# Expert gate weights brought to all partitions by DMA instead of by TensorE

## The chip, the cores and the metric

The kernel runs on the eight cores of one Trainium2 chip. Each core computes four of the thirty-two sequences from start to end; the cores do not exchange data. The metric is the time of one execution on the device, in microseconds, of the slowest core. Engines are named as in the profile: PE (TensorE, matmuls), PEld (its weight loads), DVE (VectorE), ACT (ScalarE), POOL (GpSimd), SP (SyncE, which here only issues DMAs).

## What is computed

An audio tower of one layer: a convolution with batch norm, a causal attention over 8 heads, and a feed-forward layer of eight experts. The change touches only the last part:

```python
gate_logits = relu(xf @ gw1 + gb1) @ gw2 + gb2
gate_weights = softmax(gate_logits)
top_w, top_idx = top_k(gate_weights, 2)
top_w = softmax(top_w)
combine = zeros((T, 8)).at[arange(T)[:, None], top_idx].add(top_w)
for e in range(8):
    h = gelu(xf @ we1[e] + be1[e])
    out = out + combine[:, e:e+1] * (h @ we2[e] + be2[e])
```

## The kernel before, in words

Every engine runs a list of steps in an order written out by hand; semaphores make a step wait for steps of other engines. A core's 1,008 tokens (four batches of 252) lie along the free dimension, features along the partitions. In the feed-forward stage the tokens are cut into two chunks of 504 (c = 0, 1), and a unit n (0 to 15) is one expert on one chunk: n // 8 is the chunk, expert(n) the expert.

For a chunk, `gate_centre`, `gate_square`, `gate_eps`, `gate_rstd` and `gate_norm` normalise, `gate_t` transposes, `gate_high` and `gate_low` split the result into a high and a low part (xh, xl), `gate` and `logits` make the gate's logits, and the 24 small DVE steps of `router` find the two largest and their weights. Step 21 leaves the weights in rt[2] (126 tokens x 4 tiles x 8 experts); steps 22 and 23 split them into cat. `combine_t` (PE) transposes cat, `combine_out` (ACT) copies it to comb_t: experts on the partitions, tokens along the free dimension.

For a unit n:
- `up(n)` (PE) is 2 x 3 matmuls of 504 columns (three products of high and low parts) into two PSUM banks,
- `gelu(n)` (ACT) is two activations into act_f, a ring of 8 tiles,
- `spread(n)` (PE) is one matmul of comb_t with a tile of ones and zeros (pick). It leaves the weight of unit n's expert for each token on all 128 partitions, in PSUM,
- `weigh(n)` (DVE) multiplies both halves of act_f with it, in place,
- for the units 2 to 13 `rounded(n)` (ACT) makes act_hi, and `low(n)` makes act_lo as the difference of act_f and act_hi: on POOL for n = 4, 6, 8, 10, otherwise on DVE,
- `down(n)` (PE) adds the second product to the chunk's output bank: 2 x 3 matmuls, or 2 full fp32 ones for the units 0, 1, 14 and 15.

`finish(c)` (DVE) adds the residual and SP stores the result. spread(n) of the first chunk has a single PSUM bank, so it waits for weigh(n - 1); the second chunk has two. gelu(n) waits for down(n - 8); act_hi is a ring of three, so rounded waits for the down three such units back. Ahead of this stage the attention of the last two batches (z = 3 and z - 1: `score_t`, `values`, `values_t`, `normed_t`, `output` on PE, with `values_out`, `feat_out` on ACT and `normalise`, `residual` on DVE) is interleaved with the gate of chunk 0. `keep_warm(k, bank)` issues k matmuls on idle data. In the profile's lines `up`, `gate` and the six-matmul `down` share the helper `three` (L1081 to L1083); their operands tell them apart (xh: up; gw: gate; act_hi: down).

Of the kernel before, what the change touches and what calls it, by code (L numbers as in the profile page):

```python
# [6 lines left out]
F32 = mybir.dt.float32  # L7
# [44 lines left out]
ON_POOL = (4, 6, 8, 10)  # L52
MASKED = B - 2
ON_DVE = tuple(n for n in THIRDS if n not in ON_POOL)

# [39 lines left out]
def build(nc, A, out):  # L95
    ctx = ExitStack()
    with ctx:
# [40 lines left out]
        bias_row = sb("bias_row", [TILE, 2 * D + 2 * ROT])  # L138
        hs_hi = sb("hs_hi", [D, N_TOK], F32R)
        hs_lo = sb("hs_lo", [D, N_TOK], F32R)  # L140
        sums = sb("sums", [TILE, 3, 2 * B])
# [92 lines left out]
        def score_t_bank(b, k):  # L234
# [11 lines left out]
         s_ct, s_ct_out, s_bc, s_up, s_gelu, s_down, s_weighed, s_rounded, s_low, s_low_pool, s_w2split, s_total, s_out0, s_out1, s_wsplit,  # L246
         s_gsplit, s_picked, s_be2, s_cell, s_blank) = (sem(n) for n in (
            "s_conv_in s_pack s_token s_masks s_ffn_in s_pick s_raw1 s_raw2 s_pool_c s_idle s_rowsum s_wide s_prepared s_prep s_fold s_fold_hi "
# [4 lines left out]
            "s_ct s_ct_out s_bc s_up s_gelu s_down s_weighed s_rounded s_low s_low_pool s_w2split s_total s_out0 s_out1 s_wsplit "  # L253
            "s_gsplit s_picked s_be2 s_cell s_blank").split())
        s_frames = [sem(f"s_frames{k}") for k in range(len(FRAME_PARTS))]
# [13 lines left out]
        def chunk(x, c):  # L269
            return x[:, c * CH:c * CH + CH]  # L270

        block = ctx.enter_context(nc.Block())

        @block.sync
        def _(sp):

            at = 0
            for n, s_part_in in zip(FRAME_PARTS, s_frames):
                cols = slice(at * PART_COLS, min((at + n) * PART_COLS, B_ALL * T))
                sp.dma_start(frames[:, cols], A["frames"][:, cols]).then_inc(s_part_in, 16)  # L280
                at += n
                if at == PACK_BEHIND:
                    sp.dma_start(pack[:, :], A["pack"]).then_inc(s_pack, 16)
            sp.dma_start(pick_raw[:, :, :], A["pick"]).then_inc(s_pick, 16)
            sp.dma_start(token_pack[:, :], A["token_pack"]).then_inc(s_token, 16)
            sp.dma_start(masks[:, :, :], A["masks"]).then_inc(s_masks, 16)
            sp.dma_start(w1_raw[:, :], A["we1"]).then_inc(s_raw1, 16)
            sp.dma_start(w2[:, :], A["we2"]).then_inc(s_raw2, 16)
            sp.dma_start(ffn_pack[:, :], A["ffn_pack"]).then_inc(s_ffn_in, 16)


            for b in range(B):
                p = b % 2
                sp.wait_ge(s_mt_out, b + 1)
                for half in range(2):
                    row = SLOT * half + STACK
                    sp.dma_start(stack[b % 3][row:row + 1, 0, :, :].bitcast(F32),
                                 neg_max_t[p][4 * half:4 * half + 4, :].bitcast(F32)).then_inc(s_m_dma[p], 16)

            for c in range(N_CH):  # L300
                halves = 1 + c // (N_CH - 1)
                for k in range(halves):
                    cols = slice(k * CH // halves, (k + 1) * CH // halves)
                    sp.wait_ge(s_total, 1 + c + k)
                    sp.dma_start(chunk(out, c)[:, cols], total[c][:, cols]).then_inc(s_out[c], 16)
            for c in range(N_CH):
                sp.wait_ge(s_out[c], 16 * (1 + c // (N_CH - 1)))
# [150 lines left out]
        def _(act):  # L458
# [181 lines left out]
            exp(z, 1)  # L640
            values_out(z - 1)
            gate_high(0)
            exp(z, 2)
            exp(z, 3)
            gate_relu(0)
            exp(z, 4)
            exp(z, 5)
            feat_out(z - 1)
            router_exp(0)
            act.activation(warm[:, 0:1], cell[0:TILE, 0:1], ACT.Gelu)  # L650
            gelu(0)
            router_tanh(0)
            values_out(z)
            gelu(1)
            gelu(2)
            combine_out(0)
            feat_out(z)
            gelu(3)
            gelu(4)
            gate_square(1)  # L660
            gelu(5)
            gelu(6)
            rounded(2)
            gate_high(1)
            gelu(7)
            rounded(3)
# [3 lines left out]
            router_exp(1)  # L670
            gelu(9)
            rounded(5)
            router_tanh(1)
            gelu(10)
            gelu(11)
            rounded(6)
            combine_out(1)
            rounded(7)
            gelu(12)
            rounded(8)  # L680
            rounded(9)
            gelu(13)
            rounded(10)
# [7 lines left out]
        def _(dve):  # L691
# [301 lines left out]
            def weigh(n):  # L993

                p = n % ACTS
                dve.wait_ge(s_gelu, 2 * n + 2)
                dve.wait_ge(s_bc, n + 1)
                share = bank(spread_bank(n), D, CH).rearrange("p (a b) -> p a b", a=1).to_broadcast([D, 2, CH])
                both = act_f[p][:, :, :]
                V.tensor_tensor(both, both, share, ALU.mult).then_inc(s_weighed, 1)  # L1000

# [28 lines left out]
            gate_norm(0)  # L1030
            gate_low(0)
            normalise(z - 1)
            router(0, range(R_EXP))
            router(0, range(R_EXP, R_DIFF))
            residual(z - 1)
            router(0, range(R_DIFF, R_DIFF + 4))
            router(0, range(R_DIFF + 4, R_END))
# [10 lines left out]
            weigh(4)  # L1048
            low(2)
            low(3)  # L1050
            router(1, range(R_EXP))
            weigh(5)
            weigh(6)
            router(1, range(R_EXP, R_DIFF))
            router(1, range(R_DIFF, R_DIFF + 4))
            low(5)
            router(1, range(R_DIFF + 4, R_END))
            weigh(7)
            weigh(8)
            weigh(9)  # L1060
            low(7)
            weigh(10)
# [6 lines left out]
            low(13)  # L1069
            weigh(14)  # L1070
            weigh(15)
            finish(0)
            finish(1)

        @block.tensor
        def _(pe):
# [238 lines left out]
            def combine_t(c):  # L1315
# [4 lines left out]
                last.then_inc(s_ct, 1)  # L1320

            def up(n):
                c, e = n // EXPERTS, expert(n)
# [9 lines left out]
            def spread(n):  # L1333
# [109 lines left out]
            keep_warm(4, M1)  # L1443
            score_t(z, 0)
            values(z - 1)
            gate_t(0)
            score_t(z, 1)
            values_t(z - 1)
            score_t(z, 2)
            keep_warm(1, G[1])  # L1450
            gate(0)
            up(0)
            logits(0)
            normed_t(z - 1)
            up(1)
            output(z - 1)
            values(z)
            up(2)
            values_t(z)
            up(3)  # L1460
            combine_t(0)
            normed_t(z)
            up(4)
            output(z)
            spread(0)
            bias(0)
            up(5)
            gate_centre(1)
            spread(1)
            down(0)  # L1470
            spread(2)
            up(6)
            up(7)
            spread(3)
            gate_t(1)
            down(1)
            spread(4)
            gate(1)
            up(8)
            logits(1)  # L1480
            spread(5)
            down(2)
            down(3)
            spread(6)
            up(9)
            up(10)
            spread(7)
            down(4)
            up(11)
            up(12)  # L1490
            down(5)
            combine_t(1)
            up(13)
            spread(8)
            spread(9)
            bias(1)
            down(6)
            up(14)
            spread(10)
            spread(11)  # L1500
            down(7)
            spread(12)
            down(8)
            up(15)
            spread(13)
            down(9)
            down(10)
            down(11)
            spread(14)
            spread(15)  # L1510
            down(12)
# [65 lines left out]
```

## Time and profile before

| what | us |
|---|---|
| median of 3 runs (lowest, highest) | 157.06 (156.9, 157.4) |
| the profiled execution's own time | 156.89 |
| span of its slowest core, first to last instruction | 155.1 |
| spans of the eight cores | 154.6 to 155.1 |
| busy: PE / DVE / ACT / POOL | 144.3 / 100.5 / 88.2 / 50.3 |

The profile is of one execution, on its slowest core. Starts in a timeline are microseconds from the first instruction. Matmuls are pipelined and their recorded durations overlap, so the time a matmul takes from PE is the distance from its start to the next one's. A granted clock of 1.00 holds in every stretch of this run.

### The profile page before, as it was taken

To read this page: it belongs to the slowest core of one execution; us is meant where nothing else is said; L and a number is where in the kernel's file an instruction comes from. 1 tells how busy PE (TensorE), PEld (TensorE's weight loads), DVE (VectorE), ACT (ScalarE), POOL (GpSimd) and SP (SyncE) were. 2 spreads that over 40 slices of the span, in tenths; PEclk is the share of its full clock that TensorE was granted. 3 is DMA by queue.
4 is the path that set the end of the run, shared out by engine and by line. 5 is a ranking of instruction groups with operands and counts; after the bars stand their busy time and mean duration, and the time that the engine had idled before them with its cause. 6 is when DMAs were issued, how large, how long until landed. Compare 5 with 4: busy or idle time off the path is not lost.

```text
span 155.1 us, 2414 instructions; the slowest of 8 cores (154.6 to 155.1 us)
## 1 busy us (share of the span) xinstructions
PE 144.3 (93%) x843; PEld 97.0 (63%) x849; DVE 100.5 (65%) x238; ACT 88.2 (57%) x162; POOL 50.3 (32%) x88
## 2 busy tenths in 40 slices
PE   6987999889997999899899999999999999999990
PEld 1322446457664666668566568787768888768840
DVE  4006878667789658779555332825779683999931
ACT  3152864523556217647535857975889596948500
POOL 7204503575619929433300200000206106482000
PEclk9999999999999999999999999999999999999999
DMA  4999996000000000000000000000000000000011
GB/s 138 198 297 305 319 329 251 5 4 4 0 0 2 0 6 0 0 6 0 2 4 0 2 0 0 6 0 0 0 0 0 4 0 2 0 0 4 0 67 67
DMA packets 2548, 7.85 MB, mean 51 GB/s; under 512 B 444, under 2 KB 1240, under 8 KB 2280
## 3 DMA queue, kind: packets, MB, share of 16 engines
q1 hardware_dynamic: 2392, 7.62, 16.2%
q8 instruction: 7, 0.11, 0.3%
q10 hardware_dynamic: 144, 0.07, 0.2%
q14 instruction: 5, 0.04, 0.1%
HBM read 7.14 MB, written 0.52 MB: 49 GB/s over the span
## 4 chain that ended last, share of the span: by engine, by line
PE 76%; DMA 8%; DVE 7%; POOL 2%; issue 2%; ACT 2%; SPq 1%; DVEq 0%
PE ps L1081 10%; PE ps L1083 9%; PE ps L1082 9%; DMA frames<-in_frames_dram 8%; PE ps L1112 8%; PE ps L1124 5%; PE ps L1370 4%; PE ps L1165 3%; PE ps L1260 3%; POOL act_lo L451 2%; DVE neg_max L833 2%; PE ps L1340 2%; PE ps L1198 2%; PE ps L1227 2%; PE ps L1236 2%
## 5 line engine op out<-in xcount | busy, mean ns | idle before, releaser
L1112 PE MATMUL ps<-idle 128*128 128x512 bf16 x79 | 22.4, 402 | 1.6 <-DVE idle L707 1.3
L1000 DVE TENSOR_TENSOR act_f<-act_f,ps 128x1008 f32<-128x1008 f32 x16 | 18.9, 1200 | 7.3 <-PE ps L1340 7.3
L616 ACT ACTIVATE act_f<-ps,ffn_pack 128x504 f32<-128x504 f32 x32 | 19.7, 682 | 0.6 <-PE ps L1083 0.6
L1124 PE MATMUL ps<-frames,conv_in 128*128 128x504 f32 x32 | 15.9, 630 | 2.2 <-DMA frames<-in_frames_dram 1.8
L451 POOL TENSOR_TENSOR act_lo<-act_f,act_hi 128x1008 fp32r<-128x1008 f32 x4 | 11.5, 2881 | 18.9 <-ACT act_hi L625 18.9
L833 DVE TENSOR_REDUCE neg_max<-ps 126x2 f32<-126x504 f32 (+1 forms) x24 | 15.1, 676 | 2.7 <-PE ps L1201 2.0
L1112 PEld LDWEIGHTS ps<-idle 128*128 128x128 bf16 x85 | 8.1, 104 | 10.6 <-issue 4.1
L625 ACT ACTIVATE act_hi<-act_f 128x1008 fp32r<-128x1008 f32 x12 | 12.6, 1051 | 3.4 <-DVE act_f L1000 1.8
L536 ACT ACTIVATE p<-ps 126x504 f32<-126x504 f32 x24 | 12.8, 585 | 2.4 <-PE ps L1224 0.9
L469 ACT ACTIVATE relu_other<-ps,conv_in 128x504 f32<-128x504 f32 x14 | 9.3, 678 | 6.4 <-PE ps L1124 4.8
L1081 PE MATMUL ps<-xh,w_hi 128*128 128x504 f32 x32 | 12.9, 403 | 0.0
L1083 PE MATMUL ps<-xh,w_lo 128*128 128x504 f32 x32 | 12.5, 390 | 0.0
L1082 PE MATMUL ps<-xl,w_hi 128*128 128x504 f32 x32 | 12.4, 389 | 0.0
L404 POOL TENSOR_TENSOR st<-st,half 126x4 f32<-126x4 f32 x2 | 2.1, 1032 | 30.8 <-DVE st L854 30.8
L1124 PEld LDWEIGHTS ps<-frames,conv_in 128*128 128x128 f32 x32 | 5.9, 197 | 9.6 <-DMA frames<-in_frames_dram 4.1
L1006 DVE TENSOR_TENSOR act_lo<-act_f,act_hi 128x1008 fp32r<-128x1008 f32 x8 | 10.3, 1300 | 0.5 <-ACT act_hi L625 0.4
L723 DVE BATCH_NORM_STATS2 bn<-relu_other 128x6 f32<-128x504 f32 x14 | 9.0, 676 | 1.8 <-ACT relu_other L469 1.8
L1081 PE MATMUL ps<-act_hi,w_hi 128*128 128x504 f32 x24 | 9.5, 396 | 0.3 <-POOL act_lo L451 0.3
L1082 PE MATMUL ps<-act_lo,w_hi 128*128 128x504 f32 x24 | 9.4, 391 | 0.0
L1083 PE MATMUL ps<-act_hi,w_lo 128*128 128x504 f32 x24 | 9.4, 391 | 0.0
L1165 PE MATMUL ps<-eye_r,slots 126*128 126x126 f32 x64 | 9.2, 284 | 0.1
L1165 PEld LDWEIGHTS ps<-eye_r,slots 126*128 126x128 f32 x64 | 8.1, 191 | 1.1 <-issue 0.5
(232 smaller groups left out, 295.4 us busy)
## 6 DMA issues: line engine op xcount, KB each, us to landing
frames<-in_frames_dram SPq DMA_DIRECT2D x3, 768.0 KB, 12.5
w_raw<-in_we_dram SPq DMA_DIRECT2D x1, 1024.0 KB, 17.9
w<-in_we_dram SPq DMA_DIRECT2D x1, 1024.0 KB, 19.7
frames<-in_frames_dram SPq DMA_DIRECT2D x1, 704.0 KB, 16.1
frames<-in_frames_dram SPq DMA_DIRECT2D x2, 256.0 KB, 3.5
frames<-in_frames_dram SPq DMA_DIRECT2D x1, 512.0 KB, 6.9
pack<-in_pack_dram SPq DMA_DIRECT2D x1, 493.0 KB, 10.3
out_dram<-total SPq DMA_DIRECT2D x1, 252.0 KB, 2.1
```

Of the source, the lines that this page charges most:

```text
L451: pool.tensor_tensor(act_lo[n % ACTS][:, :, :], act_f[n % ACTS][:, :, :], act_hi[k % HIGHS][:, :, :].bitcast(F32), ALU.subtract).then_inc( ...
L536: act.activation(dst, src, ACT.Exp, scale=SCALE).then_inc(s_exp, 1)
L616: act.activation(act_f[p][:, half, :], bank(UP + 2 * (n % 2) + half, D, CH), ACT.Gelu, bias=be1[:, 2 * e + half:2 * e + half + 1]).then_in ...
L625: act.activation(act_hi[k % HIGHS][:, :, :], act_f[n % ACTS][:, :, :], ACT.Identity)\
L833: V.tensor_reduce(dst, src, AX.X, ALU.max, negate=True).then_inc(s_max, 1)
L1000: V.tensor_tensor(both, both, share, ALU.mult).then_inc(s_weighed, 1)
L1081: mm(dst, w_hi, x_hi, start=first, stop=False)
L1082: mm(dst, w_hi, x_lo, start=False, stop=False)
L1083: return mm(dst, w_lo, x_hi, start=False, stop=last)
L1112: mm(bank(k, 128, 512), idle[:, 0:128], idle[:, :], start=True, stop=True)
L1124: mm(bank(c % 4, D, CH), conv_w, chunk(frames, c), start=True, stop=True).then_inc(s_conv, 1)
L1165: last = mm(bank(TR + t, D, TILE, j * TILE), src, eye_r[:, :], start=True, stop=True)
```

## The change

The weights of twelve units (n % 8 at least 2, the list SHARED) no longer come from `spread`. PE transposes rt[2] once a chunk (`shares_t`), ACT copies the 32 x 126 result to rows_t (`shares_out`), SP stores it in four DMAs to a scratch in DRAM (`store_shares`), waits until they have landed, and loads the row of each unit's expert to all 128 partitions of one of four SBUF tiles (`load_share`). `weigh(n)` reads that tile in place of PSUM. The units 0, 1, 8 and 9 keep `spread`. The order of the steps on PE, ACT and DVE is written anew. The tiles share and rows_t take the memory of hs_hi and hs_lo, last read in the attention stage.

```diff
+SHARED = tuple(n for n in range(UNITS) if n % EXPERTS >= 2)
+SHARES = 4
...
 SP
+            def store_shares(c):
+                sp.wait_ge(s_rows_out, c + 1)
+                for t in range(CT):
+                    sp.dma_start(scratch[c, :, t * TILE:(t + 1) * TILE], rows_t[t * EXPERTS:(t + 1) * EXPERTS, :])\
+                        .then_inc(s_scratch, 16)
+
+            def load_share(n):
+                i = SHARED.index(n)
+                sp.wait_ge(s_scratch, 16 * CT * (n // EXPERTS + 1))
+                if i >= SHARES:
+                    sp.wait_ge(s_weighed, SHARED[i - SHARES] + 1)
+                sp.dma_start(share[i % SHARES][:, :], scratch[n // EXPERTS, expert(n):expert(n) + 1, :].to_broadcast([D, CH]))\
+                    .then_inc(s_share[i % SHARES], 16)
+
+            for c in range(N_CH):
+                store_shares(c)
+                for n in SHARED[6 * c:6 * c + 6]:
+                    load_share(n)
...
 ACT
+            def shares_out(c):
+                act.wait_ge(s_rows, c + 1)
+                if c == 1:
+                    act.wait_ge(s_scratch, 16 * CT)
+                act.activation(rows_t[:, :], bank(1 - c, CT * EXPERTS, TILE), ACT.Identity).then_inc(s_rows_out, 1)
...
 DVE weigh(n)
-                dve.wait_ge(s_bc, n + 1)
-                share = bank(spread_bank(n), D, CH).rearrange("p (a b) -> p a b", a=1).to_broadcast([D, 2, CH])
+                if n in SHARED:
+                    i = SHARED.index(n)
+                    dve.wait_ge(s_share[i % SHARES], 16 * (i // SHARES + 1))
+                    weight = share[i % SHARES][:, :]
+                else:
+                    dve.wait_ge(s_bc, 2 * (n // EXPERTS) + n % EXPERTS + 1)
+                    weight = bank(spread_bank(n), D, CH)
...
 PE
+            def shares_t(c):
+
+                pe.wait_ge(s_router, R_END * c + 22)
+                if c == 1:
+                    pe.wait_ge(s_weighed, 2)
+                nc.tensor.transpose(bank(1 - c, CT * EXPERTS, TILE), rt[2][:, :, :].rearrange("p t e -> p (t e)"),
+                                    eye[0:TILE, 0:TILE]).then_inc(s_rows, 1)
...
 PE gate_centre(c)
+                else:
+                    pe.wait_ge(s_rows_out, 1)
 PE spread(n)
-                wait(pe, s_weighed, n - 1 if n > EXPERTS else n)
+                if n == 1:
+                    pe.wait_ge(s_weighed, 1)
+                if n == EXPERTS:
+                    pe.wait_ge(s_rows_out, 2)
```

The new orders, from the last score_t steps on (before them nothing moves):

```
PE   score_t(z,0) score_t(z,1) values(z-1) gate_t(0) score_t(z,2) keep_warm(3) gate(0) up(0) logits(0) values_t(z-1)
     values(z) normed_t(z-1) up(1) output(z-1) up(2) values_t(z) up(3) combine_t(0) normed_t(z) shares_t(0) up(4)
     output(z) spread(0) up(5) gate_centre(1) spread(1) bias(0) up(6) up(7) down(0) gate_t(1) down(1) gate(1) up(8)
     logits(1) up(9) up(10) down(2) down(3) up(11) down(4) up(12) shares_t(1) combine_t(1) down(5) spread(8) spread(9)
     up(13) bias(1) down(6) down(7) up(14) down(8) down(9) up(15) down(10) to down(15)
ACT  ... exp(z,0) exp(z,1) gate_high(0) exp(z,2) to exp(z,5) gate_relu(0) values_out(z-1) router_exp(0) feat_out(z-1)
     gelu(0) values_out(z) router_tanh(0) gelu(1) gelu(2) gelu(3) shares_out(0) feat_out(z) combine_out(0) gelu(4)
     gelu(5) gate_square(1) gelu(6) gelu(7) gate_high(1) rounded(2) rounded(3) gate_relu(1) rounded(4) gelu(8)
     router_exp(1) gelu(9) gelu(10) router_tanh(1) rounded(5) gelu(11) rounded(6) combine_out(1) shares_out(1)
     rounded(7) gelu(12) rounded(8) gelu(13) rounded(9) rounded(10) rounded(11) gelu(14) rounded(12) rounded(13) gelu(15)
DVE  gate_low(0) router(0: 0,1) normalise(z-1) router(0: 2 to 16) residual(z-1) router(0: 17 to 23) normalise(z)
     residual(z) weigh(0) weigh(1) gate_eps(1) weigh(2) gate_rstd(1) gate_norm(1) weigh(3) gate_low(1) weigh(4) low(2)
     weigh(5) router(1: 0,1) low(3) weigh(6) router(1: 2 to 23) low(5) weigh(7) weigh(8) low(7) weigh(9) weigh(10)
     low(9) weigh(11) weigh(12) low(11) weigh(13) low(12) low(13) weigh(14) finish(0) weigh(15) finish(1)
```

Before, PE had a spread(n) ahead of every weigh, keep_warm(1) ahead of gate(0), values(z-1) ahead of gate_t(0), down(5) ahead of combine_t(1); DVE had low(3) ahead of router(1: 0,1) and of weigh(5), low(5) ahead of router(1: 17 to 23), and finish(0) behind weigh(15).

## Rows read from the trace of the kernel before

**Rows 1.** The page's chain of work that ended last, by engine.
```profile
PE 76%; DMA 8%; DVE 7%; POOL 2%; issue 2%; ACT 2%; SPq 1%; DVEq 0%
```

**Rows 2.** Busy us (and instructions) of PE, PEld, DVE, ACT, POOL by stretch.
```profile
105.00:130.00 25.00, 25.00 (x117) 19.51 (x116) 18.79 (x42) 19.05 (x35) 5.53 (x3) 1.00 0.00 1
130.00:152.00 22.00, 21.09 (x84) 15.33 (x83) 16.78 (x16) 12.38 (x16) 7.00 (x3) 1.00 0.03 12
```

**Rows 3.** Waits from 105 to 152: us in total, times, longest.
```profile
DVE act_f L1000 <- PE ps L1340: 7.3, 7, 2.5
```

**Rows 4.** Timeline of PE: start, us, line, operation.
```profile
102.41 0.41 PE L1279 MATMUL ps<-pack,o_tok 126*128 126x126 f32 x2
...
112.50 0.59 PE L1299 MATMUL ps<-pack,xn 126*128 126x126 f32 x4
...
129.42 0.56 PE L1319 MATMUL ps<-eye_r,cat 126*128 126x126 f32 x4
...
138.99 0.40 PE L1081 MATMUL ps<-xh,w_hi 128*128 128x504 f32 x1
...
140.36 0.39 PE L1340 MATMUL ps<-comb_t,pick 128*128 128x504 f32 x1
140.59 0.39 PE L1081 MATMUL ps<-act_hi,w_hi 128*128 128x504 f32 x1
```

**Rows 5.** The chain in order of time: start, us, what.
```profile
148.06 3.39 PE ps L1370 x8
```

**Rows 6.** Timeline of ACT.
```profile
102.61 0.59 ACT L575 ACTIVATE comb_t<-ps 128x504 fp32r<-128x504 f32 x1 [0.85 <-PE ps L1319]
...
107.59 0.28 ACT L552 ACTIVATE sq<-ps 126x128 f32<-126x128 f32 x1 [1.83 <-PE ps L1293]
```

**Rows 7.** Timeline of DVE; in brackets idle time before.
```profile
110.94 0.15 DVE L860 TENSOR_TENSOR st<-st 126x4 f32<-126x4 f32 x1
...
111.52 0.69 DVE L869 TENSOR_TENSOR xn<-ps,st 126x512 f32<-126x512 f32 x1
...
122.38 0.18 DVE L910 TENSOR_REDUCE rs<-rt 126x4 f32<-126x32 f32 x1
...
127.97 0.19 DVE L942 TENSOR_TENSOR cat<-rt,cat 126x32 fp32r<-126x32 f32 x1
...
133.97 1.20 DVE L1006 TENSOR_TENSOR act_lo<-act_f,act_hi 128x1008 fp32r<-128x1008 f32 x1
...
136.49 1.97 DVE L1006 TENSOR_TENSOR act_lo<-act_f,act_hi 128x1008 fp32r<-128x1008 f32 x1
138.39 2.31 DVE L1000 TENSOR_TENSOR act_f<-act_f,ps 128x1008 f32<-128x1008 f32 x2
```

**Rows 8.** Timeline of POOL.
```profile
128.78 2.37 POOL L451 TENSOR_TENSOR act_lo<-act_f,act_hi 128x1008 fp32r<-128x1008 f32 x1 [7.99 <-ACT act_hi L625]
134.10 3.30 POOL L451 TENSOR_TENSOR act_lo<-act_f,act_hi 128x1008 fp32r<-128x1008 f32 x1 [2.94 <-ACT act_hi L625]
```

**Rows 9.** Timeline of DVE and of POOL near 48.5 us.
```profile
48.46 0.82 DVE L815 TENSOR_TENSOR slots<-x_tok,slots 126x288 fp32r<-126x288 f32 x2
...
47.35 0.72 POOL L364 TENSOR_TENSOR w_lo<-w_raw,w_hi 128x256 fp32r<-128x256 f32 x1
...
48.49 1.37 POOL L364 TENSOR_TENSOR w_lo<-w_raw,w_hi 128x256 fp32r<-128x256 f32 x1
```

**Rows 10.** DMA share by slice; SP issues with duration (ns), us to landing.
```profile
DMA  4999996000000000000000000000000000000011
...
frames<-in_frames_dram SPq DMA_DIRECT2D x2, 256.0 KB, 3.5
...
out_dram<-total SPq DMA_DIRECT2D x1, 252.0 KB, 2.1
...
L297 SPq DMA_DIRECT2D stack<-neg_max_t x8: 572/573/692, 55.0 to 85.0; - x8
...
L305 SPq DMA_DIRECT2D out_dram<-total x3: 344/353/431, 148.7 to 152.4; - x3
```

More of the change, by code:

```diff
@@ L138, in build @@
         bias_row = sb("bias_row", [TILE, 2 * D + 2 * ROT])
-        hs_hi = sb("hs_hi", [D, N_TOK], F32R)
-        hs_lo = sb("hs_lo", [D, N_TOK], F32R)
+        with ExitStack() as hs_mem:
+            hs_hi = sb("hs_hi", [D, N_TOK], F32R, hs_mem)
+            hs_lo = sb("hs_lo", [D, N_TOK], F32R, hs_mem)
+        share = [sb(f"share{i}", [D, CH]) for i in range(SHARES)]
+        rows_t = sb("rows_t", [CT * EXPERTS, TILE])
         sums = sb("sums", [TILE, 3, 2 * B])
@@ L246, in build @@
          s_ct, s_ct_out, s_bc, s_up, s_gelu, s_down, s_weighed, s_rounded, s_low, s_low_pool, s_w2split, s_total, s_out0, s_out1, s_wsplit,
-         s_gsplit, s_picked, s_be2, s_cell, s_blank) = (sem(n) for n in (
+         s_gsplit, s_picked, s_rows, s_rows_out, s_scratch, s_be2, s_cell, s_blank) = (sem(n) for n in (
             "s_conv_in s_pack s_token s_masks s_ffn_in s_pick s_raw1 s_raw2 s_pool_c s_idle s_rowsum s_wide s_prepared s_prep s_fold s_fold_hi "
@@ L253, in build @@
             "s_ct s_ct_out s_bc s_up s_gelu s_down s_weighed s_rounded s_low s_low_pool s_w2split s_total s_out0 s_out1 s_wsplit "
-            "s_gsplit s_picked s_be2 s_cell s_blank").split())
+            "s_gsplit s_picked s_rows s_rows_out s_scratch s_be2 s_cell s_blank").split())
+        s_share = [sem(f"s_share{k}") for k in range(SHARES)]
         s_frames = [sem(f"s_frames{k}") for k in range(len(FRAME_PARTS))]
@@ L270, in chunk @@
             return x[:, c * CH:c * CH + CH]
+        scratch = nc.dram_tensor("shares", (N_CH, EXPERTS, CH), F32).ap()
         block = ctx.enter_context(nc.Block())
@@ L640, in _ @@
             exp(z, 1)
-            values_out(z - 1)
             gate_high(0)
@@ L644, in _ @@
             exp(z, 3)
-            gate_relu(0)
             exp(z, 4)
             exp(z, 5)
-            feat_out(z - 1)
+            gate_relu(0)
+            values_out(z - 1)
             router_exp(0)
             act.activation(warm[:, 0:1], cell[0:TILE, 0:1], ACT.Gelu)
+            feat_out(z - 1)
             gelu(0)
+            values_out(z)
             router_tanh(0)
-            values_out(z)
             gelu(1)
             gelu(2)
+            gelu(3)
+            shares_out(0)
+            feat_out(z)
             combine_out(0)
-            feat_out(z)
-            gelu(3)
             gelu(4)
+            gelu(5)
             gate_square(1)
-            gelu(5)
             gelu(6)
+            gelu(7)
+            gate_high(1)
             rounded(2)
-            gate_high(1)
-            gelu(7)
             rounded(3)
@@ L671, in _ @@
             gelu(9)
+            gelu(10)
+            router_tanh(1)
             rounded(5)
-            router_tanh(1)
-            gelu(10)
             gelu(11)
@@ L677, in _ @@
             combine_out(1)
+            shares_out(1)
             rounded(7)
@@ L680, in _ @@
             rounded(8)
+            gelu(13)
             rounded(9)
-            gelu(13)
             rounded(10)
@@ L996, in weigh @@
                 dve.wait_ge(s_gelu, 2 * n + 2)
-                dve.wait_ge(s_bc, n + 1)
-                share = bank(spread_bank(n), D, CH).rearrange("p (a b) -> p a b", a=1).to_broadcast([D, 2, CH])
+                if n in SHARED:
[5 more added lines that the diff above has]
+                    weight = bank(spread_bank(n), D, CH)
                 both = act_f[p][:, :, :]
-                V.tensor_tensor(both, both, share, ALU.mult).then_inc(s_weighed, 1)
+                V.tensor_tensor(both, both, weight.rearrange("p (a b) -> p a b", a=1).to_broadcast([D, 2, CH]), ALU.mult)\
+                    .then_inc(s_weighed, 1)
             def low(n):
@@ L1031, in _ @@
             gate_low(0)
+            router(0, range(R_EXP))
             normalise(z - 1)
-            router(0, range(R_EXP))
             router(0, range(R_EXP, R_DIFF))
+            router(0, range(R_DIFF, R_DIFF + 4))
             residual(z - 1)
-            router(0, range(R_DIFF, R_DIFF + 4))
             router(0, range(R_DIFF + 4, R_END))
@@ L1049, in _ @@
             low(2)
+            weigh(5)
+            router(1, range(R_EXP))
             low(3)
-            router(1, range(R_EXP))
-            weigh(5)
             weigh(6)
@@ L1055, in _ @@
             router(1, range(R_DIFF, R_DIFF + 4))
+            router(1, range(R_DIFF + 4, R_END))
             low(5)
-            router(1, range(R_DIFF + 4, R_END))
             weigh(7)
             weigh(8)
+            low(7)
             weigh(9)
-            low(7)
             weigh(10)
@@ L1070, in _ @@
             weigh(14)
+            finish(0)
             weigh(15)
-            finish(0)
             finish(1)
@@ L1444, in _ @@
             score_t(z, 0)
+            score_t(z, 1)
             values(z - 1)
             gate_t(0)
-            score_t(z, 1)
-            values_t(z - 1)
             score_t(z, 2)
-            keep_warm(1, G[1])
+            keep_warm(3, G[1])
             gate(0)
@@ L1453, in _ @@
             logits(0)
+            values_t(z - 1)
+            values(z)
             normed_t(z - 1)
@@ L1456, in _ @@
             output(z - 1)
-            values(z)
             up(2)
@@ L1462, in _ @@
             normed_t(z)
+            shares_t(0)
             up(4)
@@ L1465, in _ @@
             spread(0)
-            bias(0)
             up(5)
@@ L1469, in _ @@
             spread(1)
-            down(0)
-            spread(2)
+            bias(0)
             up(6)
             up(7)
-            spread(3)
+            down(0)
             gate_t(1)
             down(1)
-            spread(4)
             gate(1)
@@ L1480, in _ @@
             logits(1)
-            spread(5)
+            up(9)
+            up(10)
             down(2)
             down(3)
[L1484 to L1487, printed above, removed]
+            up(11)
             down(4)
-            up(11)
             up(12)
+            shares_t(1)
+            combine_t(1)
             down(5)
-            combine_t(1)
-            up(13)
             spread(8)
             spread(9)
+            up(13)
             bias(1)
             down(6)
+            down(7)
             up(14)
[L1499 to L1502, printed above, removed]
             down(8)
+            down(9)
             up(15)
-            spread(13)
-            down(9)
             down(10)
             down(11)
-            spread(14)
-            spread(15)
             down(12)
```

## The prediction

> **What bounds the kernel now.** I read the chain of waits first. TensorE makes up 76% of it [rows 1]. I then read the stretches one by one: from 105 to 130 us TensorE is busy for all of 25.00 us, and from 130 to 152 us for 21.09 of 22, while VectorE has 18.79 and 16.78 us of work there [rows 2]. So in the expert stage TensorE is full and VectorE is three quarters full. The list of waits says the same from the other side: VectorE waits 7.3 us, in seven places, for the product that spreads a gate weight [rows 3]. Those waits cost nothing today, because the engine waited for is the full one. In the timeline an expert's first product, six matmuls, goes from 138.99 to 140.36, 1.37 us, and a spread product holds its slot from 140.36 to 140.59, 0.23 us [rows 4]. The last matmul, four of the eight of the last two units, ends at 148.06 + 3.39 = 151.45 [rows 5]. What follows it, and the profiled run's 156.89 us, is not touched by the change. Sums are made against 156.89; the median of the runs, 157.06, is 0.17 above it, so a sum on the profiled run may come out that much low.
>
> **What is taken from TensorE.** Twelve spreads go: 12 x 0.23 = -2.76 us. Added are two more warming products (a slot of 0.23 each is the nearest row; +0.46) and two shares_t. The nearest row to those is two transposes from 102.41 that keep TensorE 0.41 [rows 4], so 0.1 to 0.4 each; I take 0.2, +0.4. TensorE's own account is therefore -1.9 us. The moved values, values_t and normed_t of the last batches keep their work and change places with products that were ready anyway. gate(0) waits for gate_low(0), which is some 0.7 us later because gate_t(0) now stands behind a score_t; the values_t that filled the time has moved out and the two warming products fill it. Were they not there, the wait would be as long. I cost these moves at 0 to +0.3 and take 0.
>
> **What is put on the other engines.** A weight now goes PE transpose, ScalarE copy to rows_t, four stores, a wait on the SP queue, one load. The ScalarE copy is nearest to the 0.28 us of a 128-column activation [rows 6]. The queue spends 0.35 to 0.57 us per issue [rows 10], so the fourth store starts 1.05 to 1.7 us after the first. A store lands in about 2.1 us by the 252 KB output. The load, which reads one row 128 times, is not shown: at least the 2.1 us of that output, at most the 3.5 us of 256 KB of frames, which shared the engines with other loads [rows 10]. With 0.15 for wake-ups the chain is 5.3 to 7.5 us; I take 1.4 + 2.0 + 2.3 + 0.15 = 5.85, nearer the lower end, since little else is on the DMA engines then.
>
> It has to be in time twice. First half: shares_t(0) follows combine_t(0), which ended near 102.4 [rows 4] and is 0.5 later now; the copy is done at 103.65, and the first share lands at 109.5. Behind weigh(2) on VectorE stand gate_rstd(1) (0.6) and gate_norm(1) (0.69), and gate_t(1) waits for them; TensorE came to gate_t(1) at 112.50 [rows 4, 7] and comes at 112.50 - 0.46 (two spreads) + 0.7 = 112.7. So weigh(2), 1.2, may start until 110.2: 0.7 us to spare. The loads of units 6 and 7, and of 12 to 15, wait for a ring place freed some 5 us before use; they are hidden by that.
>
> Second half: combine_t(1) stood at 129.42 [rows 4]. Now six spreads (-1.38) and down(5) (-1.37) are no longer ahead of it, and 0.46 + 0.4 is: 127.5, its end 127.95. combine_out, 0.59, and the copy, 0.28 [rows 6], end at 128.9, and the share of unit 10 lands at 134.75. rounded(7) to rounded(10) stand on ScalarE behind that copy; they wait for weighs anyway.
>
> **What the twelve weighs become.** This is the term that decides. A weigh now reads act_f from SBUF and the weight from PSUM; a low reads both inputs from SBUF. In the trace VectorE's low at 136.49 took 1.97 us while GpSimd's low was running (134.10 to 137.40), and that one took 3.30 instead of the 2.37 it has at 128.78 undisturbed, having begun beside VectorE's low of 133.97. The two weighs of 138.39, with an input in PSUM, took 2.31 for two, no longer than elsewhere [rows 7, 8]. So two-SBUF-input work of VectorE and GpSimd's low exclude each other: GpSimd holds VectorE off for up to 2.23 us. After the change the twelve weighs are of the first kind. The Trainium skill says this outright (SBUF — State Buffer, section "Who interferes with whom"): a VectorE instruction with two SBUF inputs and a GpSimd instruction that reads SBUF take the shared port as an exclusive lock, and whoever issues first has it for the whole instruction; the trace's 1.97 and 3.30 agree.
>
> Place by place. GpSimd's low(4) starts at about 117.9, as VectorE ends weigh(5); low(3) waits until 120.1, 1.9 us. low(3) is still done (121.3) before TensorE wants it (121.8), but weigh(6) and the 22 router steps behind it (122.38 to 128.16 less one low, 4.7 us [rows 7]) end at 127.1, just when TensorE comes for combine_t(1). The cover is used up. Then low(6) follows weigh(7), 129.5 to 131.75; low(7) waits for it until 131.75; low(8) follows low(7), 132.9 to 135.15. weigh(10) can start at the later of its share, 134.75, and that port, 135.15.
>
> From there VectorE has no free time: ten weighs and lows at 1.12 (two start 1.12 apart [rows 7]), finish(0), now ahead of weigh(15), 0.6, and once GpSimd's low(10), 2.23. 135.15 + 11.2 + 0.6 + 2.23 = 149.2; down(15), half of 3.39, ends at 151.0, against 151.45 before. In the chain VectorE also waits for act_hi in two places (rounded(11), rounded(13)), 0 to 0.6; I take 0.3. A share late within its bounds adds 0 to 2; I take 0.25 for it. -0.45 + 0.3 + 0.25 = +0.1: **157.0 us**. TensorE's gain is there, but it ends as idle time in front of low parts; VectorE sets the end.
>
> **Rivals.**
> *TensorE stays the bound.* If weighs from SBUF don't exclude GpSimd, or its low(8) and low(10) fall where VectorE waits anyway, the end is TensorE's account: 156.89 - 1.9 = 155.0. For it: VectorE had a quarter free [rows 2]. Against: the 1.97 and 3.30. Without the lock the chain from 134.75 would end 2.6 earlier, under TensorE's end, so the account would hold.
>
> *The shares come late.* Decides when the chain is longer than about 6.3 us. At its upper end of 7.5, weigh(2) starts at 111.15, 0.95 past its limit, and everything behind it shifts by that; unit 10's share then lands at 128.9 + 0.95 + 7.5 = 137.35, the port is free at 136.1: 1.25 more. Together +2.2 - 0.45 + 0.3: 158.9. For it: one row read 128 times by eight cores, which no row shows. Against: the DMA engines have next to nothing to do in that time [rows 10]. By the Trainium skill (DMA: Bandwidth & Descriptors, section "Anatomy of one DMA") a transfer costs about 2.0 us plus its bytes at 436 GB/s; as an estimate the load would take 2.6 and the chain 6.2 us, which is just in time.
>
> *GpSimd is starved.* At 48.49 a GpSimd instruction that took 0.72 just before took 1.37: it waited behind both of two VectorE instructions in a row, 48.46 to 49.28 [rows 9]. If low(10), asked for at 137.6, waits until VectorE stops for rounded(13) at 143.2, then down(10), rounded(13), low(13), two weighs and down(15) follow one another: end at 154.4, **159.8 us**. By the rule of the Trainium skill named above (SBUF — State Buffer, same section) it would go in after one instruction.
>
> **How the numbers follow.** What this kernel's measurement can tell from no change is 0.3%, 0.47 us. Forecast case 0.41 (its own range 156.4 to 157.7), TensorE bound 0.28, shares late 0.22, starved 0.09. Of the forecast case 0.06 lies below 156.6, 0.27 within 0.3%, 0.08 above; of the late shares 0.02 is within. So faster 0.34, same 0.29, slower 0.37. The range 154.8 to 159.2 takes in the bounds of the chain and leaves out the starved case and the ends of the others, some 0.17.
>
> **What would show it.** The PE timeline has four L-lines of spread left and shares_t twice; from 135 us TensorE waits, 2 us in all, for act_lo. VectorE's weighs of 1.2 us stretch where GpSimd's low runs, and those take over 3. The list of waits has VectorE waiting for a DMA (share) ahead of weigh(2) and weigh(10); the longer of these than 0.5 us ahead of weigh(10) means the chain is late. The prediction is wrong if TensorE is as full after 135 us as before (faster), if the loads land in well over 3 us, or if one GpSimd low takes more than 5 us (both slower).

## The result and the profile after

The changed kernel takes 160.34 us (median of 4 runs) against 156.98 for the kernel before beside it: a ratio of 1.0211 [1.0185, 1.0236]. That is 3.3 us above the forecast and 1.1 above its range. The cores, which lay within 0.5 us of each other before, now have spans from 156.3 to 158.7 us. All readings of after are of the slowest one, core 6, unless another is named.

The chain of work that ended last, by engine, answers to [rows 1]:

```profile
PE 65%; DVE 13%; DMA 11%; issue 4%; ACT 2%; SPq 2%; DVEq 0%; ACTq 0%
```

TensorE's share fell from 76 to 65%, VectorE's rose from 7 to 13, DMA's from 8 to 11. The windows (busy PE, PEld, DVE, ACT, POOL, then granted clock, DMA share, GB/s), as in [rows 2]:

```profile
105.00:130.00 25.00, 23.82 (x111) 18.24 (x110) 20.13 (x42) 20.32 (x37) 4.39 (x3) 1.00 0.27 63
130.00:156.00 26.00, 22.13 (x84) 14.98 (x83) 22.87 (x17) 11.86 (x17) 7.54 (x3) 1.00 0.24 71
```

TensorE has idle time in both stretches now: 1.2 us where it had none, and 3.9 in the second, 1.0 of it behind its last matmul. The list of waits (who, for whom: total, times, longest) names some of it:

```profile
ACT act_hi L657 <- DVE act_f L1039: 7.7, 5, 2.8
...
PE ps L1121 <- DVE act_lo L1046: 2.5, 5, 0.6
...
DVE act_f L1039 <- ACT act_f L648: 2.3, 2, 1.9
...
PE ps L1341 <- DVE xn L903: 0.8, 1, 0.8
```

VectorE's 7.3 us behind spread products [rows 3] are gone, and TensorE waits for low parts in their place. The third row has to be read with care: it puts VectorE's wait of 1.9 us down to gelu, yet gelu(2) had long been done. That instruction, weigh(2), also waits for its share, and the DMA is the true releaser. The largest cost stands in no wait list at all. It shows as long durations in VectorE's timeline (undisturbed, one of these takes 1.20):

```profile
111.64 1.21 DVE L1039 TENSOR_TENSOR act_f<-act_f,share 128x1008 f32<-128x1008 f32 x1 [1.88 <-ACT act_f L648]
...
119.68 3.02 DVE L1046 TENSOR_TENSOR act_lo<-act_f,act_hi 128x1008 fp32r<-128x1008 f32 x1
...
128.43 1.20 DVE L1046 TENSOR_TENSOR act_lo<-act_f,act_hi 128x1008 fp32r<-128x1008 f32 x1
129.55 3.37 DVE L1039 TENSOR_TENSOR act_f<-act_f,share 128x1008 f32<-128x1008 f32 x1
...
136.74 2.85 DVE L1039 TENSOR_TENSOR act_f<-act_f,share 128x1008 f32<-128x1008 f32 x1 [0.38 <-ACT act_f L648]
...
140.63 4.49 DVE L1039 TENSOR_TENSOR act_f<-act_f,share 128x1008 f32<-128x1008 f32 x2
```

and beside it GpSimd's, as in [rows 8]:

```profile
118.84 2.80 POOL L477 TENSOR_TENSOR act_lo<-act_f,act_hi 128x1008 fp32r<-128x1008 f32 x1 [7.99 <-ACT act_hi L657]
129.42 2.44 POOL L477 TENSOR_TENSOR act_lo<-act_f,act_hi 128x1008 fp32r<-128x1008 f32 x1 [7.78 <-ACT act_hi L657]
136.15 2.38 POOL L477 TENSOR_TENSOR act_lo<-act_f,act_hi 128x1008 fp32r<-128x1008 f32 x1 [4.29 <-ACT act_hi L657]
140.74 3.31 POOL L477 TENSOR_TENSOR act_lo<-act_f,act_hi 128x1008 fp32r<-128x1008 f32 x1 [2.22 <-ACT act_hi L657]
```

Each long VectorE instruction ends 1.06 or 1.07 us after a GpSimd low ends, about the time of one undisturbed. Over the undisturbed durations (1.20; 2.31 for two) VectorE is held 1.82 + 2.17 + 1.65 + 2.18 = 7.8 us: low(3), weigh(7), weigh(10), and one of weigh(11) and weigh(12). The chain in order of time shows the way of the second half's share, and answers to [rows 5] in its last line:

```profile
129.93 0.26 ACT rows_t L603
130.21 0.28 SPq L310
...
131.21 1.23 DMA shares<-rows_t
132.46 4.18 DMA share<-shares
136.74 1.48 DVE act_f L1039
...
151.59 3.39 PE ps L1423 x8
```

From the end of the copy (130.19) to the landing (136.64) are 6.45 us; in the first half the same way took 7.4. The last matmul ends at 154.98, 3.53 later than before. In TensorE's timeline, two places of [rows 4] and one stall ahead of a low part:

```profile
114.09 0.65 PE L1341 MATMUL ps<-pack,xn 126*128 126x126 f32 x4 [0.81 <-DVE xn L903]
...
128.77 0.64 PE L1361 MATMUL ps<-eye_r,cat 126*128 126x126 f32 x4
...
148.62 0.47 PE L1121 MATMUL ps<-act_hi,w_hi 128*128 128x504 f32 x1 [0.64 <-DVE act_lo L1046]
```

### The profile page after: what moved, and what is told of

Its sections match the earlier page's. It is cut to its first block, busy times and chain, and to the rows that moved or that the text cites. A ratio compares the mean times of both kernels' runs of the same rounds, so it can differ in the third digit from the quotient of the medians.

```text
span 158.7 us, 2418 instructions; the slowest of 8 cores (156.3 to 158.7 us)
## 1 busy us (share of the span) xinstructions
PE 144.5 (91%) x835; PEld 95.3 (60%) x841; DVE 107.3 (68%) x238; ACT 88.7 (56%) x164; POOL 49.7 (31%) x88
## 4 chain that ended last, share of the span: by engine, by line
PE 65%; DVE 13%; DMA 11%; issue 4%; ACT 2%; SPq 2%; DVEq 0%; ACTq 0%
DMA frames<-in_frames_dram 8%; PE ps L1152 8%; PE ps L1121 8%; PE ps L1123 7%; PE ps L1122 7%; PE ps L1164 5%; DVE act_f L1039 4%; PE ps L1205 3%; PE ps L1423 3%; DMA share<-shares 3%; PE ps L1300 2%; DVE act_lo L1046 2%; DVE neg_max L867 2%; PE ps L1238 2%; PE ps L1267 2%
## 5 line engine op out<-in xcount | busy, mean ns | idle before, releaser
L1152 PE MATMUL ps<-idle 128*128 128x512 bf16 x81 | 23.4, 408 | 1.6 <-DVE idle L741 1.3
L1039 DVE TENSOR_TENSOR act_f<-act_f,share 128x1008 f32<-128x1008 f32 x12 | 20.3, 1699 | 2.3 <-ACT act_f L648 2.3
L477 POOL TENSOR_TENSOR act_lo<-act_f,act_hi 128x1008 fp32r<-128x1008 f32 x4 | 10.9, 2731 | 22.3 <-ACT act_hi L657 22.3
L1046 DVE TENSOR_TENSOR act_lo<-act_f,act_hi 128x1008 fp32r<-128x1008 f32 x8 | 11.4, 1429 | 0.0
```

Of the source, the lines that this page charges most:

```text
L1039: V.tensor_tensor(both, both, weight.rearrange("p (a b) -> p a b", a=1).to_broadcast([D, 2, CH]), ALU.mult)\
L1046: V.tensor_tensor(act_lo[n % ACTS][:, :, :], act_f[n % ACTS][:, :, :], act_hi[k % HIGHS][:, :, :].bitcast(F32), ALU.subtract).then_inc(s_l ...
L1152: mm(bank(k, 128, 512), idle[:, 0:128], idle[:, :], start=True, stop=True)
```

## The experiments

Two suspects stand apart in this profile: the port that VectorE and GpSimd exclude each other from, and the shares that land late. The first four kernels, changes to the kernel after, take away each, both, and test one cause of the lateness. The kernel before took 157.56 us beside them. As it took 156.93 to 157.56 in the different groups, what runs of different groups save is compared by their ratios to it.

**Weights from PSUM.** The weigh steps read a PSUM bank that holds other data, so all twelve multiply with wrong weights. The DMAs stay, and so does weigh's wait for them. (To keep that bank free, shares_t writes to another one, and spread(8) waits for weigh(7).)

```diff
-                    weight = share[i % SHARES][:, :]
+                    weight = bank(BC, D, CH)
```

> All stores and loads of the shares and all orders stay as changed, and every weigh still waits for its share; but it multiplies with what spread(1) or spread(8) left in PSUM, so the twelve units get a wrong weight. Only the second operand's memory differs. Port theory (two SBUF inputs on VectorE and GpSimd's low exclude each other): the four stretched instructions of VectorE, 7.9 us of blocking in all, return to 1.2 us each and GpSimd's lows to 2.4; what stays is the late first share; 156.2 us (155.5 to 157). Late-share theory (the loads of 4 to 6 us set the time): 159.5 or more, as the loads are the same. Order theory (the new orders are worse by themselves): 159 or more.

Measured: 157.91 us, 1.003 [0.9997, 1.0063]. Its spans run from 152.3 to 155.9, so the cores differ more than after. VectorE's timeline on the slowest (core 7):

```profile
119.10 2.60 DVE L1046 TENSOR_TENSOR act_lo<-act_f,act_hi 128x1008 fp32r<-128x1008 f32 x1
...
128.54 1.20 DVE L1039 TENSOR_TENSOR act_f<-act_f,ps 128x1008 f32<-128x1008 f32 x1
...
137.60 1.21 DVE L1039 TENSOR_TENSOR act_f<-act_f,ps 128x1008 f32<-128x1008 f32 x1 [3.46 <-DMA share<-shares]
```

weigh(7) takes 1.20 in place of 3.37, with GpSimd's low running beside it: one operand moved to PSUM and the blocking is gone. (low(3), with two operands in SBUF, is still held.) But now weigh(10) waits 3.46 us for its share in the open. The port hid the late share; the time lies between the two theories' figures, because both are at work.

**Shares loaded early.** In place of the twelve loads the four share tiles are loaded once, from an input, after the last projection, so they hold other data and nothing waits for them; weigh reads them in SBUF.

```diff
+            sp.wait_ge(s_proj, B)
+            for i in range(SHARES):
+                sp.dma_start(share[i][:, :], A["we1"][:, i * CH:i * CH + CH]).then_inc(s_share[i], 16)
```

> The four share tiles are loaded once, from an input, right after the last projection; the twelve loads are left out, the stores stay, and weigh reads the tiles in SBUF as changed, so the twelve units get a wrong weight. Nothing can be late. Port theory: the stretched instructions stay (3.0, 3.4, 2.9 and 2 us more in a pair, or the like); only the wait ahead of weigh(2) goes, with gate_t(1)'s stall behind it; 158.3 us (157.8 to 159). Late-share theory: 155 to 156.

Measured: 159.83 us, 1.0152 [1.0127, 1.0177]. By the ratios (1.0211 to 1.0152) only 0.9 us better than after, although no share is late. On its slowest core, 3:

```profile
109.64 1.20 DVE L1034 TENSOR_TENSOR act_f<-act_f,share 128x1008 f32<-128x1008 f32 x1
...
128.58 3.37 DVE L1034 TENSOR_TENSOR act_f<-act_f,share 128x1008 f32<-128x1008 f32 x1
...
139.66 4.49 DVE L1034 TENSOR_TENSOR act_f<-act_f,share 128x1008 f32<-128x1008 f32 x2
```

weigh(2) starts 2 us earlier than after, but weigh(7) and the pair 11 and 12 are held just as long, and weigh(10), whose share is there, takes 3.31 us (from 135.31) in place of 2.85. The late-share theory alone falls (it asked for 155 to 156), and so does the port's sum (158.3).

**Both.** The two edits together (weigh by other data from PSUM, loads early).

> Both edits at once: no late share and no second SBUF input; the twelve units get a wrong weight. What is left of the change is twelve products fewer, two transposes, two warming products and the new orders. Port and late-share theories together: TensorE's own account, 155.0 us (154.6 to 155.6). Order theory: above 157.

Measured: 154.82 us, 0.9825 [0.9802, 0.9848]. Windows of the slowest core, 0:

```profile
105.00:130.00 25.00, 25.00 (x117) 19.52 (x116) 20.43 (x42) 21.18 (x39) 5.26 (x3) 1.00 0.01 2
130.00:150.00 20.00, 19.49 (x79) 14.34 (x77) 15.93 (x16) 11.27 (x15) 5.34 (x3) 1.00 0.04 15
```

TensorE is full again, and the last matmul ends at 149.50. So the new orders cost nothing by themselves, and without the two suspects TensorE's gain comes out: from the ratio 1.0211 to 0.9825 are 6.1 us, the loss of 3.3 and a gain of 2.7 over the kernel before. The two don't add: the port alone removed gives 2.8 (to 1.003), the late shares alone 0.9, both 6.1. Each covers the other.

**Distinct rows.** The loads stay in their places, but read 128 different rows of an input in place of one row of the scratch, so the weights are other data.

```diff
-                sp.dma_start(share[i % SHARES][:, :], scratch[n // EXPERTS, expert(n):expert(n) + 1, :].to_broadcast([D, CH]))\
+                sp.dma_start(share[i % SHARES][:, :], A["we1"][:, (i % SHARES) * CH:(i % SHARES) * CH + CH])\
```

> The loads keep their place, waits, size and number, but read 128 different rows of an input in place of one row 128 times; the twelve units get a wrong weight. If the one row read by all descriptors is what makes a load take 4.2 to 6.1 us, a load lands in 2.1 to 3.5 us and the time falls to that of the run with early shares, 158.3. If not, loads stay at 4 to 6 us and the time at 160.3.

Measured: 160.57 us, 1.0203 [1.0173, 1.0233]; no change. On core 7 the loads land after (lowest, median, highest)

```profile
DMA to landing us min/median/max: 2.9/3.8/5.2
```

against 4.5/5.2/6.3 on the same core of the kernel after. Over the eight cores the medians are 3.8 to 4.6 here and 3.9 to 5.2 after, so one row read 128 times may cost something, but on the slowest cores the first load of the first half is as late as ever: weigh(2) starts at 111.5, after at 111.6. The idea that the row explains the time falls.

The next four undo single steps. The kernel before took 156.93 us beside them.

**Gate first.** On VectorE gate_rstd(1) and gate_norm(1) go ahead of weigh(2).

```diff
-            weigh(2)
             gate_rstd(1)
             gate_norm(1)
+            weigh(2)
```

> VectorE does gate_rstd(1) and gate_norm(1) ahead of weigh(2), so that gate_t(1) no longer stands behind the first share. If the port alone sets the end of the second half (as with the weights loaded early, 159.8), the late first half cost some 0.5 to 1.0 us on the slowest cores and the time is 159.5 (159.2 to 159.9). If the late shares are the main cost, this takes half of them away and the time is 158.5 or less. No change at all (160.3) if the spread between the cores has another cause.

Measured: 159.43 us, 1.0144 [1.0106, 1.0182], and the spans close up to 156.6 to 157.2. So the spread between the cores after was the first half's share, and it cost the slowest core some 0.9 us.

**VectorE first.** GpSimd's low(6) waits for weigh(7).

```diff
+                if n == 6:
+                    pool.wait_ge(s_weighed, 8)
```

> GpSimd's low(6) waits for weigh(7), so that the tie of the prediction goes to VectorE as the prediction had it. Tie theory (the order in which the two take the port costs the time): weigh(7) no longer stretches by 2.2 us, weigh(10) then starts when its share lands, at about 136.7 on the slowest core, and is not held by low(8) (1.65 us): 158.6 (158.0 to 159.2). If only the amount of GpSimd's work counts, the blocking comes back elsewhere and the time is 160.3 (within 0.4).

Measured: 159.87 us, 1.0173 [1.0138, 1.0209]: less than expected. The cores say why:

```profile
core 4: 157.7 us, clock 0.998
...
core 6: 154.5 us, clock 1.000
```

In VectorE's timeline of core 6 the share of unit 10 is there early:

```profile
127.77 1.20 DVE L1041 TENSOR_TENSOR act_f<-act_f,share 128x1008 f32<-128x1008 f32 x1
...
134.55 1.31 DVE L1041 TENSOR_TENSOR act_f<-act_f,share 128x1008 f32<-128x1008 f32 x1 [0.88 <-DMA share<-shares]
```

and on core 4 weigh(10) starts at 137.40 after 2.16 us of waiting for it. weigh(7) is back at 1.20 on both. Where the share comes in time the tie is worth some 1.5 us (spans of 154.5 to 154.9 on three cores, against 156.3 for the best core after); the slowest core, which makes the time, has no use for it.

**Both of these.**

> Both of the two edits before: VectorE has the tie, and the gate stands ahead of weigh(2). If the two steps that failed (tie, late first share) are all that separates the prediction from the result, the time is 157.0 to 157.9: the router of the second half ends 0.5 to 1.0 us earlier, so the share of unit 10 lands earlier by that too. If the share of unit 10 (6.5 us behind rows_t instead of 5.85) keeps its cost, near the upper end of that. If the edits do not add, 158.5.

Measured: 158.46 us, 1.0091 [1.0059, 1.0122]. 1.9 us of the miss are back, 1.5 are not. On the slowest core, 3, what is left is the share of unit 10, whose load takes 5.2 us:

```profile
136.63 1.21 DVE L1041 TENSOR_TENSOR act_f<-act_f,share 128x1008 f32<-128x1008 f32 x1 [2.67 <-DMA share<-shares]
```

GpSimd's low(8), before it, ends early:

```profile
132.59 2.50 POOL L479 TENSOR_TENSOR act_lo<-act_f,act_hi 128x1008 fp32r<-128x1008 f32 x1 [0.81 <-ACT act_hi L659]
```

The port is therefore free from 135.09, and VectorE waits for the share alone. The prediction had weigh(10) start at 135.15; it starts 1.48 later, and the time is 1.46 above 157.0.

**All lows on VectorE**, and the gate first. GpSimd does no low; low(4) stands among the router steps, low(6), low(8) and low(10) behind weigh(7), weigh(9) and weigh(11).

```diff
-ON_POOL = (4, 6, 8, 10)
+ON_POOL = ()
```

> All lows on VectorE, none on GpSimd, and the gate ahead of weigh(2). Port theory: 7.9 us of blocking go, four lows of 1.12 come (4.5), so VectorE gains 3.4 us less what it waits for the share of unit 10 (0 to 1.5): 157.0 (156.2 to 157.8). TensorE's account, the floor, is 154.8. If VectorE's own amount of work is what sets the end, four more lows make it 160.3 to 162.

Measured: 157.11 us, 1.0018 [1.0001, 1.0035]. VectorE gains by doing more work: four lows of 1.12 cost less than the blocking did (2.0 us from the gate-first kernel, by the ratios). No weigh takes longer than 1.21 here. VectorE still waits ahead of weigh(10), on core 3:

```profile
136.22 1.21 DVE L1039 TENSOR_TENSOR act_f<-act_f,share 128x1008 f32<-128x1008 f32 x1 [2.16 <-DMA share<-shares]
```

The next two start from there; the last one is a control that starts from the kernel before, which took 157.51 us beside the three.

**First load alone.** The queue waits for the load of unit 2, and of unit 10, before it issues the next.

```diff
+                    if n in (2, 10):
+                        i = SHARED.index(n)
+                        sp.wait_ge(s_share[i % SHARES], 16 * (i // SHARES + 1))
```

> As all lows on VectorE (157.1), but the queue waits until the load of unit 2, and that of unit 10, has landed before it issues the next load. If loads are slow because four to six of them share the core's DMA engines, these two land in 2.5 to 3.5 us in place of 5 to 6, and weigh(10) starts 1.5 to 2 us earlier; the loads behind them are late by some 3 us, so the time is 157 to 158. If a load of one row to all partitions is slow by itself, the two still take 4 to 6 us, the ones behind them are late by as much, and the time is 159.5.

Measured: 164.08 us, 1.0384 [1.0311, 1.0457], worse than either figure. A load alone is not much faster: on core 3 it lands 4.79 us after its issue in the first half and 4.06 in the second, and the next one lands late by as much. Core 3 while only that load is under way (last three columns: clock, DMA share, GB/s):

```profile
107.00:108.00 1.00, 1.00 (x10) 0.92 (x9) 0.00 (x0) 0.80 (x4) 0.00 (x0) 1.00 0.02 2
108.00:109.00 1.00, 1.00 (x6) 0.82 (x5) 0.99 (x1) 0.85 (x7) 0.00 (x0) 1.00 0.86 87
109.00:110.00 1.00, 1.00 (x6) 0.84 (x5) 0.29 (x2) 0.90 (x2) 0.63 (x1) 1.00 0.70 81
110.00:111.00 1.00, 1.00 (x6) 0.80 (x6) 0.48 (x3) 0.99 (x2) 0.38 (x1) 1.00 0.65 89
```

The load is issued at 106.44. For 1.5 us next to nothing moves, then the DMA engines are busy for 0.65 to 0.86 of each microsecond at 81 to 89 GB/s. So the crowd of loads on the same core isn't the cause. (The other seven cores load at the same time; whether that slows a load was not tested.) Most of the rest of the time above 159.5 goes with TensorE's clock on the slowest core, 5, where TensorE waited 3.84 us behind the late shares:

```profile
115.00:120.00 5.00, 1.29 (x3) 0.84 (x4) 3.15 (x4) 1.05 (x1) 0.00 (x0) 0.78 0.62 186
120.00:130.00 10.00, 10.00 (x33) 8.32 (x32) 7.33 (x18) 6.91 (x9) 0.00 (x0) 0.60 0.19 22
```

In the second stretch it does 33 matmuls; core 3, at a clock of 1.00, does 50. Core 5 ends 4.5 us behind core 3 (spans of 163.3 and 158.8).

**Unit 10 by TensorE.** Eleven weights by DMA; unit 10's by one more product.

```diff
-SHARED = tuple(n for n in range(UNITS) if n % EXPERTS >= 2)
+SHARED = tuple(n for n in range(UNITS) if n % EXPERTS >= 2 and n != 10)
...
             down(6)
+            spread(10)
```

> As all lows on VectorE (157.1), but unit 10's weight comes from TensorE again (one product more, 0.23 us); eleven weights still come by DMA. If the share of unit 10 is what is left (2.2 us of VectorE's wait ahead of weigh(10) on the slowest core), VectorE goes on without a gap, unit 11's share lands before it is wanted, and the time falls by about 2.0, to 155.1 (154.8 to 155.6), below the kernel before. If the gap only moves to unit 11's share, 156.5 to 157.1.

Measured: 156.36 us, 0.9922 [0.9897, 0.9946]: faster than both kernels. Of the 2.0 us expected, the ratios (1.0018 to 0.9922) give 1.5. On the slowest core, 7, the gap shrank from 2.16 to

```profile
137.14 1.21 DVE L1039 TENSOR_TENSOR act_f<-act_f,share 128x1008 f32<-128x1008 f32 x1 [0.34 <-DMA share<-shares]
```

ahead of weigh(11), and from there VectorE has no free time up to finish(0). TensorE is nearly full too, busy for 19.30 of the 20 us from 130 to 150, and waits for a low once, 0.63 us; its last matmul ends at 150.45.

**The kernel before with its lows on VectorE**, as a control.

```diff
-ON_POOL = (4, 6, 8, 10)
+ON_POOL = ()
```

> The kernel before, with all lows on VectorE and nothing else changed (all weights from TensorE): a control for the two runs beside it. TensorE is full in this stage, so its time should be that of the kernel before, 156.9 (156.6 to 157.4). If VectorE becomes the bound here too, 157.5 or more; if the lows on GpSimd cost the kernel before something, under 156.5, and then the gain of the run beside it is not all from the DMA weights.

Measured: 161.19 us, 1.0222 [1.0186, 1.0258], which is the case of VectorE as the bound (157.5 or more). On core 0 (a span of 157.2, a clock of 0.998) TensorE waits for a low in the first half, and VectorE for a spread in the second:

```profile
126.10 0.47 PE L1085 MATMUL ps<-act_hi,w_hi 128*128 128x504 f32 x1 [1.88 <-DVE act_lo L1006]
```

```profile
133.97 2.32 DVE L1000 TENSOR_TENSOR act_f<-act_f,ps 128x1008 f32<-128x1008 f32 x2 [2.00 <-PE ps L1344]
```

After that VectorE's chain has no gap. The slowest core, 5 (159.0), has the same wait of 1.88 and then a clock of 0.92 from 115 to 130 and 0.95 from 130 to 140, so not all of the 2.2% is VectorE's work. Moving the lows is therefore no gain in itself; of the two kernels it helped the one whose weights come from SBUF. The order of the control was not tuned, so its 2.2% is no measure of what the best one would cost.

## Why the prediction was wrong

The bound was right: VectorE's chain behind weigh(10) sets the end. The moment at which that chain can start was wrong: weigh(10) could start at 135.15 by the prediction, and its undisturbed 1.20 began at 136.74 + 2.85 - 1.20 = 138.39. These 3.24 us are nearly all of the 3.43 by which the last matmul ends later than forecast (154.98 for 151.55). Step by step:

- **TensorE's account, -1.9 us:** right, or a little small. With both other costs gone the last matmul ends at 149.50, 1.95 before that of the kernel before; the ratio of the times makes it 2.7 us. The moved values and the late gate(0) cost nothing that shows, as said.
- **The exclusion of VectorE and GpSimd:** right, from two rows of before. low(3) was to be held 1.9 us and was held 1.82; low(10) was to cost 2.23 and cost 2.18; and one operand in PSUM ends it.
- **"low(6) follows weigh(7), 129.5 to 131.75":** this step failed. GpSimd had its operands at 129.42, while VectorE's low(5) was still running, and weigh(7) was due at 129.55. GpSimd went first, by 0.13 us, and weigh(7) was held 2.17. The prediction gave VectorE the first turn without working out when GpSimd would ask. By the Trainium skill (SBUF — State Buffer, section "Who interferes with whom") whoever issues first has the port; this trace agrees (129.42 against 129.55).
- **The load at 2.3 us:** mis-sized, the second failure. It measured 4.18 on the chain (5.1 for the first load of the first half); the store (1.23 for 2.0) and the four issues (1.0 for 1.4) were shorter, so the chain is 6.45 in place of 5.85. The 0.15 for wake-ups had no row; the chain shows 0.04 up to the landing and 0.10 behind it. The nearest row of before, 3.5 us for a load of 256 KB, had been kept only as the upper bound, and loads of well over 3 us were the prediction's own sign of being wrong. By the Trainium skill (DMA: Bandwidth & Descriptors, section "Anatomy of one DMA"), 2.0 us plus the bytes at 436 GB/s, the prediction's estimate was 2.6. That section's fit is for transfers issued by GpSimd; SyncE issues these, and no load here came that fast (2.9 at the least).
- **"0.7 us to spare" ahead of weigh(2):** wrong with it. The first chain took 7.4 us, gate_t(1) waited 0.81, and combine_t(1) stood at 128.77 for 127.5, so that everything of the second half, its share too, came later by that.
- **The rival "The shares come late"**, from 6.3 us on, was therefore true in its condition, and its two places were the right ones; but its sum has the port free at 136.1, with the tie still VectorE's, and it stood as a case of its own. The two come together: tie and first half are 1.9 us of the miss (by the run with both undone), the share of unit 10 the other 1.5.
- **"GpSimd is starved":** fell. low(10) was asked for at 140.74, waited for one VectorE instruction and took 3.31.
- **After weigh(10):** 15.85 + 0.3 us to the last matmul were forecast, and 0.25 for a late share; 138.39 to 154.98 = 16.6 came. (Its terms add up to 150.9 for the end of down(15), not 151.0.)

The lost tie was no matter of luck. On all eight cores of after, and in the runs with weights from PSUM, early shares and the gate first, GpSimd asks 0.13 to 0.15 us ahead of weigh(7), though the moment itself moves by some 2 us. Both sides start from one router step on VectorE, which ScalarE's tanh waits for (after):

```profile
125.93 0.16 DVE L958 TENSOR_TENSOR rs<-rs 126x4 f32<-126x4 f32 x1
...
126.12 0.21 ACT L597 ACTIVATE rs<-rs 126x4 f32<-126x4 f32 x1 [0.98 <-DVE rs L958]
```

From there ScalarE has rounded(5), gelu(11) and rounded(6) ahead of low(6), and VectorE the rest of the router and low(5) ahead of weigh(7). The two sums decide who is first, and the prediction made neither.

## What to carry to other kernels

Work moved off a full engine brings a new place for its operand and a new delay, and both need a price: here the product's PSUM operand had kept VectorE out of GpSimd's way, and the product's place in the order had kept the weight in time. Two such costs can hide each other, so undo them one at a time and together: alone they showed 2.8 and 0.9 us, together 6.1. A tie between two engines within a few tenths of a microsecond is a case of its own in a forecast, with its price on both sides; add up both chains from the step that they share. And the first use behind a DMA chain may be better left on the old path, as unit 10 was in the version that beat both kernels.

## What the runs showed of the hardware

A load of 252 KB by 128 rows of 2,016 bytes on all eight cores landed 2.9 to 6.8 us after its issue; the only one under way on its core took as long (4.79 and 4.06 us on core 3, the first at 81 to 89 GB/s with the DMA engines busy 0.65 to 0.86); why it moves so slowly is not settled by these runs. A store of 4 KB to DRAM landed in 1.22 to 1.92 us. The blocks on the shared port appear in no list of waits here, only as longer instructions (3.37 us for 1.20) and as "issue" in the chain (1.19 us from 138.32 and 2.07 us from 142.98). In the run with the first load alone the granted clock of core 5 went from 1.00 to 0.60 of full, nearer the lower of its two levels (1.2 GHz) than the upper (2.4 GHz), in the 10 us after a stretch in which TensorE had been busy for 1.29 of 5 us.
